# Masked products of one unit in another order: the AND's mask first, the XOR's after

## The diff under test

A unit's 32 products are no longer interleaved by mask. TensorE waits for mask 1 (the AND's, semaphore `m2_ready`). In the 14 inner units of a strip it then makes the 16 products of mask 1 for all four blocks, waits for mask 0 (the XOR's, `m1_ready`), and makes the 16 products of mask 0, each block's last raising `l1_done`. In the first and last unit of a strip it waits for both masks and goes block by block as before, though within a block mask 1's eight products now come ahead of mask 0's. The start flag of the strip's accumulation moves to mask 1.

```diff
--- before.py
+++ after.py
@@ -880,21 +880,34 @@
                         need("v_den_lo")
                     need("v_lo1", chunk_of(c) + 1)
                     need("v_lo2", chunk_of(c) + 1)
-                pe.wait_ge(m1_ready, u + 1)
-                for b in range(B):
-                    if c == 0:
-                        after(pe, att_ready, 2 * B * (s - 1) + 2 * b + 2)
+
+                def products(b, k):
+
+                    mask = M[:, u % 2, k, :].bitcast(F8).rearrange("p (q i l) -> p q i l", q=PAIRS, l=2)
                     for q in range(PAIRS):
                         for l in range(2):
                             tile = 2 * PAIRS * c + 2 * q + l
-                            for k in range(2):
-                                mask = M[:, u % 2, k, :].bitcast(F8).rearrange("p (q i l) -> p q i l", q=PAIRS, l=2)
-                                last = pe.matmul(psA[:, b, VW * k:VW * k + VW], mask[:, q, b * P:b * P + P, l],
-                                                 V[:, tile, VP * k:VP * k + VW],
-                                                 start=(c == 0 and q == 0 and l == 0 and k == 0),
-                                                 stop=(c == US - 1 and q == PAIRS - 1 and l == 1),
-                                                 skip_group_check=True)
-                    last.then_inc(l1_done, 1)
+                            last = pe.matmul(psA[:, b, VW * k:VW * k + VW], mask[:, q, b * P:b * P + P, l],
+                                             V[:, tile, VP * k:VP * k + VW],
+                                             start=(c == 0 and q == 0 and l == 0 and k == 1),
+                                             stop=(c == US - 1 and q == PAIRS - 1 and l == 1),
+                                             skip_group_check=True)
+                    return last
+
+                pe.wait_ge(m2_ready, u + 1)
+                if c in (0, US - 1):
+                    pe.wait_ge(m1_ready, u + 1)
+                    for b in range(B):
+                        if c == 0:
+                            after(pe, att_ready, 2 * B * (s - 1) + 2 * b + 2)
+                        products(b, 1)
+                        products(b, 0).then_inc(l1_done, 1)
+                else:
+                    for b in range(B):
+                        products(b, 1)
+                    pe.wait_ge(m1_ready, u + 1)
+                    for b in range(B):
+                        products(b, 0).then_inc(l1_done, 1)
 
             def sums(v):
```

## The computation

```python
h = relu(layernorm(x)); Wh = h @ W
e = leaky_relu((Wh @ a1)[:, None] + (Wh @ a2)[None, :], 0.2)
attention = softmax(where(adj > 0, e, -9e15), axis=1)
x = x + elu(attention @ Wh)
h = relu(layernorm(x))
x = x + relu((adj.T @ h) @ U.T / adj.sum(0)[:, None])
```

## Where the time went without the edit

| | |
|---|---|
| time, median of 3 runs | 893.04 us (890.87 to 893.22) |
| the profiled execution's own time | 891.13 us |
| its span in the profile | 889.2 us |
| TensorE matmuls busy | 860.0 us (97%) |
| TensorE weight loads busy (overlap the matmuls) | 852.1 us (96%) |
| VectorE busy | 697.9 us (78%) |
| ScalarE busy | 560.5 us (63%) |
| chain that ended last | TensorE 85%, VectorE 5%, ScalarE 4% of the span |
| mean granted TensorE clock | 0.988 of full speed |

### One profiled run, no edit

One profiled execution on the slowest core, in us unless ns is written; L12 is line 12 of the kernel. 1 busy time (PEld: TensorE's weight loads), 2 busy tenths in 40 slices (PEclk: granted clock), 3 DMA queues, 4 the chain that ended last, 5 costly groups with the idle time before them and its releaser, 6 DMA issues.

```text
span 889.2 us, 33437 instructions
## 1 busy us (share of the span) xinstructions
PE 860.0 (97%) x14676; PEld 852.1 (96%) x14676; DVE 697.9 (78%) x1247; ACT 560.5 (63%) x996; POOL 303.4 (34%) x595
## 2 busy tenths in 40 slices
PE   5889999999999999999999999999999999999997
PEld 4789999999999999999999999999999999999996
DVE  6879778778787878778787877778787877877676
ACT  4478886767576666767576666757666676676101
POOL 3543433233342314233241323333231423332423
PEclk9699999999999999999999999999999999999999
DMA  7999999998888896988889797988889698820133
GB/s 139 117 126 108 121 113 121 113 111 94 85 102 92 99 105 87 101 85 102 86 106 100 87 105 92 95 86 102 89 103 106 72 104 86 91 29 8 44 73 84
DMA packets 53746, 83.77 MB, mean 94 GB/s; under 512 B 10656, under 2 KB 18912, under 8 KB 53600
## 3 DMA queue, kind: packets, MB, share of 16 engines
q0 software_dynamic: 33792, 67.11, 76.8%
q1 hardware_dynamic: 18608, 13.47, 5.4%
q10 hardware_dynamic: 1200, 1.05, 0.4%
HBM read 278.73 MB, written 4.23 MB: 318 GB/s over the span
## 4 chain that ended last, share of the span: by engine, by line
PE 85%; DVE 5%; ACT 4%; issue 1%; POOL 1%; POOLq 0%; DVEq 0%; ACTq 0%
PE psA L892 47%; PE psL L914 23%; PE psT L871 11%; PE psA L914 3%; ACT below L737 2%; DVE masks L555 1%; DVE masks L559 1%; DVE below L545 1%; PE psA L955 1%; POOL p L313 1%; ACT att L748 0%; DVE sums L571 0%; PE psT L946 0%; DVE adj_ring L608 0%; ACT V L723 0%
## 5 line engine op out<-in xcount | busy, mean ns | idle before, releaser
L737 ACT ACTIVATE below<-s_rows,t_column 128x512 int8<-128x512 f32 x767 | 483.2, 719 | 62.4 <-DVE masks L555 62.1
L892 PE MATMUL psA<-V,masks 128*128 128x130 f16 x8192 | 509.0, 221 | 7.5 <-DVE masks L559 7.4
L892 PEld LDWEIGHTS psA<-V,masks 128*128 128x128 fp8e4 x8192 | 477.0, 98 | 9.0 <-issue 5.0
L914 PE MATMUL psL<-h,adj_ring 128*128 128x129 f16 x3712 | 248.3, 220 | 0.2 <-DVE sums L571 0.2
L571 DVE TENSOR_TENSOR sums<-sums,psL 128x516 f32<-128x516 f32 x216 | 149.4, 692 | 125.6 <-issue 113.3
L914 PEld LDWEIGHTS psL<-h,adj_ring 128*128 128x128 fp8e4 x3712 | 219.6, 98 | 0.6 <-issue 0.3
L555 DVE TENSOR_TENSOR masks<-psT,below 128x1024 uint16<-128x1024 uint16 x256 | 175.6, 686 | 18.9 <-ACT below L737 8.0
L559 DVE TENSOR_TENSOR masks<-psT,masks 128x1024 uint16<-128x1024 uint16 x256 | 177.1, 692 | 8.9
L871 PE MATMUL psT<-ident,adj_ring 128*128 128x128 bf16 x2048 | 157.2, 220 | 0.0
L545 DVE TENSOR_SCALAR below<-s_rows,neg_t_column 128x512 int8<-128x512 f32 x257 | 136.4, 531 | 0.3 <-ACT s_rows L728 0.3
L871 PEld LDWEIGHTS psT<-ident,adj_ring 128*128 128x128 bf16 x2048 | 126.0, 98 | 0.2
(11 more groups left out here) (132 smaller groups left out, 420.8 us busy)
## 6 DMA issues: line engine op xcount, KB each, us to landing
adj_ring<-adj POOLq DMA_DIRECT2D x64, 1024.0 KB, 13.9
s_rows<-s_dram SPq DMA_DIRECT2D x15, 256.0 KB, 6.1
xb<-x SPq DMA_DIRECT2D x16, 128.0 KB, 2.9
x_dram<-xb SPq DMA_DIRECT2D x16, 128.0 KB, 5.7
out<-adj_ring SPq DMA_DIRECT2D x8, 256.0 KB, 2.6
adj_ring<-x SPq DMA_DIRECT2D x2, 512.0 KB, 5.9
adj_ring<-x ACTq DMA_DIRECT2D x2, 512.0 KB, 6.3
adj_ring<-L_gnn_W SPq DMA_DIRECT2D x2, 16.0 KB, 4.5
```

Source lines behind the costliest of these rows:

```text
L737: last = act.activation(G[:, u % GB, q, :, l], srow[:, u // US % SR, :], ACT.Sign, bias=tcol[:, tile:tile + 1])
L892: last = pe.matmul(psA[:, b, VW * k:VW * k + VW], mask[:, q, b * P:b * P + P, l], V[:, tile, VP * k:VP * k + VW], start=(c == 0 and q == 0 ...
L914: last = pe.matmul(sum_bank(v, i)[:, HW * t:HW * t + HW], ring[:, start:start + P], h2[:, s % 3, b, 0:HW], start=(t == 0 and b == 0), stop ...
```

## Expected

The prediction took TensorE to bound the kernel over most of its length. Gains of 0.69 us (unit 3), 0.69 us (units 21 and 24) and 0.6 us (late stretch), about 2.0 us, gave 891.0 us, range 888.9 to 893.2.

## Timing with the edit

New time over old: 0.9977, so close to no change.

| | before | changed |
|---|---|---|
| time, median of 9 runs | 893.04 us (890.87 to 893.45) | 889.59 us (889.34 to 891.05) |
| ratio | | 0.9977, 95% interval 0.9967 to 0.9986 |
| the profiled execution's own time | 891.13 us | 891.05 us |
| its span | 889.2 us | 889.2 us |
| matmuls busy | 860.0 us | 861.7 us |

What follows compares the result with a forecast made beforehand.

Steps and rivals of the forecast that it cites:

- the saturated middle: Between 600 and 750 us TensorE's matmuls are busy 150.00 of 150.00 us, so an earlier wait saves nothing there.
- the order costs nothing: All split units: four accumulations in a row to the same PSUM columns cost nothing, 220 ns a matmul against 221.
- The strongest reason named for a slower kernel: Middle of 224 units: added wait breaks weight-load overlap, costing 5.0 us, ending near 896.0 us; slower by over 0.3%: 0.09.
- 0.69 us for unit 3: Early run of waits up to unit 3, which waits 2.76 us: one gain of 0.69 us.
- 0.69 us for units 21 and 24: Units 21 and 24, waiting 0.67 and 1.17 us after strip 0's end: one gain of 0.69 us.
- 0.6 us for the late stretch: Late stretch, where the second layer's sums have stopped: a gain of 0.6 us.
- the first gain: The 0.69 us claimed for the run of waits up to unit 3.
- The rule that a unit's gain is the next one's wait: Where VectorE and ScalarE set the pace, successive gains don't add up; each independent run of waits counts once.
- The other two terms: The 0.69 us for units 21 and 24 and the 0.6 us for the late stretch.

## Afterwards

### Why the prediction was right, and where it was not

The main cause: in the changed kernel TensorE starts a unit when the AND is done, one XOR (0.69 us) earlier, and this is kept at two places only, where the last wait for masks before a stretch without such waits stands: unit 24, followed by the second layer's sums, and unit 248, followed by the last units and the end. From the AND of unit 24 to the second layer's first sums the time fell from 12.39 to 11.66 us, and from unit 236 to unit 254 it fell from 42.46 to 41.74: 1.45 us of the measured 2.05 (1.25 to 2.95). With units 24 and 248 put back to waiting for both masks, and every other inner unit split, the stretches were 12.41 and 42.50 us and the time 0.9995 (0.9985 to 1.0006) of the kernel before.

- That the saturated middle gives nothing was right: from the first sums to unit 236 both kernels, and one with the new order but both waits ahead of it, take 656.85 us.
- That the order costs nothing was right. Four accumulations in a row to the same columns run as the alternating ones: 32 products in 1.81 us, start to start 56.6 ns, in either order. The Trainium skill, "TensorE: Matmul & The Clock Gate", section "Wait — 56ns, not 53.3ns?", gives the columns divided by 2.4 GHz plus about 2.5 ns; an estimate by it for 130 columns is 56.7 ns, and the trace agrees.
- The strongest reason named for a slower kernel, that the added wait would break the overlap of weight loads with products, did not come about: the 656.85 us hold 182 split units, at the same pace as before.
- The sum was 0.69 us for unit 3, 0.69 us for units 21 and 24, and 0.6 us for the late stretch, 2.0 us in all. It had one term too many. The step that failed is that units 21 and 24 "follow strip 0's end, so that they move with the first gain". They don't: counted from the start-up product that spreads s over the partitions, the AND of unit 24 comes at 78.39 us before and at 78.40 after the change. ScalarE's signs fix it: with one sign activation left out for that unit the AND came at 77.78 us, and VectorE waited 1.01 us ahead of it instead of 1.62. Besides, unit 15 closes strip 0, is not split, and waited 0.32 us for its XOR: unit 3 starts 0.72 us earlier after that start-up product than before the change, unit 15 only 0.24. So the 0.69 us for unit 3 are lost on the way, and TensorE spends them waiting. The rule that a unit's gain is the next one's wait was stated, and then not applied across the strip's end.
- The other two terms were right in place and near in size: 0.73 us measured for 0.69 and 0.72 for 0.6.
- A condition was missed. The prediction looked for waits with idle time only. With units 24 and 248 split alone the kernel gained nothing (0.9998), because unit 25 then waited 0.69 us for its own XOR, where it had shown no idle time before. With two units split at each place, the last that waits and the one behind it, 0.18 and 0.16 us were kept; with four 0.53 and 0.53. VectorE makes masks faster than TensorE uses them, but it has to win a whole XOR's time first: over four units it won 0.61 us.
- The median, 889.59 us, lies inside the range of 888.9 to 893.2 and below the 891.0 named. That a sum with a term too many still meets the ratio's 2.05 us is in part luck. The trace accounts for 1.45 us; the other 0.6 lies within the interval of the ratio, and no run here settles whether it is real. Nor is it shown that the medians' 3.45 us are the change's: in two later series the kernel before had medians of 891.69 and 892.35 us instead of 893.04, and its single executions differ by 2 us and more.

### What to carry to other kernels

When a consumer waits for the later of two results, splitting its work by result starts it earlier by one producer step. In this kernel the gain is kept only behind the last wait in front of a stretch in which the consumer is always busy, since earlier gains are spent waiting for whatever fixes that wait. So take the moment at which the first result of that wait is made as zero, and count the gain from there. The units behind that wait need the split too, even those without idle time, until the producer has won the step back. To go on, look at what fixes the last wait: here leaving out one ScalarE activation in each of two units, which breaks those units' signs and only prices them, gave 1.09 us on top of the change's 1.45.

### What the runs showed of the hardware

Executions differ at the start by about as much as this change is worth, in part because TensorE works at about half its rate for a time that is not the same in each. Eight start-up products (L831) in the timeline of the kernel before:

```profile
14.65 1.14 PE L831 MATMUL psA<-adj_ring 128*128 128x132 f32 x8 [1.65 <-DVE adj_ring L445]
```

The same eight in the changed kernel:

```profile
14.63 2.10 PE L831 MATMUL psA<-adj_ring 128*128 128x132 f32 x8 [0.82 <-DVE adj_ring L445]
```

1.14 us against 2.10 for the same work, one part of the 1.50 us by which the changed kernel's execution was late at the product that spreads s over the partitions. The granted clock from 13 to 17 us is 1.00 in both, so that column doesn't account for it; what does is open.

Behind TensorE's idle time ahead of unit 3 (2.76 us before, 2.75 in the other kernels named here) the column does show it. Windows of the kernel before: busy us of TensorE's matmuls and weight loads, VectorE, ScalarE and GpSimd, then the granted clock, DMA share and GB/s:

```profile
54.00:56.00 2.00, 2.00 (x20) 1.80 (x18) 1.97 (x5) 2.00 (x4) 1.48 (x2) 0.50 1.06 108
56.00:58.00 2.00, 2.00 (x32) 1.99 (x33) 0.61 (x2) 1.76 (x4) 1.56 (x2) 0.91 1.06 112
58.00:60.00 2.00, 2.00 (x39) 2.00 (x37) 1.97 (x4) 2.00 (x4) 1.26 (x2) 1.00 1.06 108
```

Windows of the kernel with four units split at each place:

```profile
54.00:56.00 2.00, 2.00 (x20) 1.80 (x18) 1.97 (x5) 2.00 (x4) 1.48 (x2) 0.50 1.07 108
56.00:58.00 2.00, 2.00 (x20) 1.99 (x21) 0.41 (x1) 1.76 (x4) 1.56 (x2) 0.50 1.07 113
58.00:60.00 2.00, 2.00 (x22) 2.00 (x20) 1.48 (x3) 2.00 (x4) 1.26 (x2) 0.50 1.06 108
```

Half the granted clock, 1.2 GHz instead of 2.4, until about 56 us in the one and about 60 us in the other, with the same waits up to there (only the order of products within a block differs). The AND of unit 24 came 80.29 us after the product that spreads s in the latter, 1.9 us later than in the kernel before. In the kernel split in units 24 and 248 alone, whose program is that of the four-unit kernel up to unit 24, the same 2.75 us of idle time was followed by a granted clock of 1.00 from 54 to 60 us, and the AND came at 78.10 us. So this idle time alone doesn't settle whether the clock falls, or for how long. The Trainium skill, "TensorE: Matmul & The Clock Gate", section "What's actually happening", says that the clock falls back when the engine has been idle and that the moment of the change varies from run to run, by 500 ns either way. These rows agree that it varies, but the two rises lie some 4 us apart. A change of 1 to 2 us is therefore better read from stretches of a trace behind such places than from whole times.
